# Two conditioned transformer blocks on one core: scores of the first head pairs laid out with keys on partitions, row maxima subtracted by a small diagonal product, LayerNorm moved off ScalarE

## The diff under test

In pair 0 of every chunk the query and key weights (and biases) change places on the host, so that the scores come with keys on partitions. The row maximum is then a VectorE reduction with `apply_transpose`, GpSimd spreads it into a diagonal form (`diag`), and eight products of a 32x32 block of ones with 32 rows of `diag` subtract it in PSUM, in place of the two products with the identity. ScalarE's exponential writes `probs_T` directly, and the VectorE transpose of that pair goes. Normalising leaves ScalarE: before attention VectorE does it with mean and rstd, before the MLP GpSimd does it with the negated mean, and the product of mean and rstd is no longer formed. On VectorE the first statistics stand ahead of the constants and of silu. The zero products become 8, 2 and 3 at the start (before: 11, 2 and 4) and 7 and 3 ahead of two named steps. PSUM banks for scores go to the slot that comes free first in the list, and the whole list is new.

```diff
-ON_PE = (0,)
+TURNED = ((0,), (0,))
+ON_PE = ()
+ON_POOL = (
+    (0, 0, 1), (0, 1, 1), (0, 2, 1), (0, 3, 1), (1, 0, 1), (1, 1, 1), (1, 2, 1), (1, 3, 1),
+)
...
+WARM = {
+    ('masked', 0, 0, 0): 7, ('turn_gate', 1, 2, 0): 3,
+}
...
-BUSY = (11, 2, 4)
+BUSY = (8, 2, 3)
...
 # gpsimd
-            def center(layer, c, part):
+            def hat(layer, c, part):
                 pool.wait_ge(neg_ready, nth("neg", layer, c, part))
                 pool.wait_ge(rstd_ready, nth("rstd", layer, c, part))
-                pool.tensor_tensor(mean_rstd[:, c], mean_neg[:, c], rstd[:, c], ALU.mult).then_inc(mean_ready, 1)
+                for t in range(CT):
+                    last = pool.tensor_scalar(x_hat[:, c, t], x_tok[:, CT * c + t], mean_neg[:, c, t:t + 1],
+                                              rstd[:, c, t:t + 1], ALU.add, ALU.mult)
+                last.then_inc(pool_hat_ready, 1)
+
+            def diagonal(layer, c, pair):
+                pool.wait_ge(max_ready, nth("max", layer, c, pair))
+                eye = vec[:, EYE0:EYE0 + QUAD]
+                pool.tensor_tensor(diag[:, c, pair].rearrange("p (n q) -> p n q", q=SEQ),
+                                   eye.unsqueeze(1).broadcast_to([P, PAIR * CT * HPG, SEQ]),
+                                   row_max[:, c, pair].unsqueeze(2).broadcast_to([P, PAIR * CT * HPG, SEQ]),
+                                   ALU.mult).then_inc(diag_ready, 1)
...
 # scalar
-            def hat(layer, c, part):
-                act.wait_ge(mean_ready, nth("center", layer, c, part))
-                for t in range(CT):
-                    last = act.activation(x_hat[:, c, t], x_tok[:, CT * c + t], ACT.Identity,
-                                          scale=rstd[:, c, t:t + 1], bias=mean_rstd[:, c, t:t + 1])
-                last.then_inc(hat_ready, 1)
...
+            def exp_turned(layer, c, pair):
+                act.wait_ge(shifted_ready, nth("shifted", layer, c, pair))
+                act.activation(probs_T[:, c, pair].rearrange("p (i n) -> p i n", i=PAIR), slot_of(layer, c, pair),
+                               ACT.Exp, scale=SCORE_SCALE[layer]).then_inc(turned_ready, 1)
...
 # vector
+            def hat(layer, c, part):
+                dve.wait_ge(rstd_ready, nth("rstd", layer, c, part))
+                for t in range(CT):
+                    last = dve.tensor_scalar(x_hat[:, c, t], x_tok[:, CT * c + t], mean_var[:, c, t, 0:1],
+                                             rstd[:, c, t:t + 1], ALU.subtract, ALU.mult)
+                last.then_inc(hat_ready, 1)
...
             def row_maximum(layer, c, pair):
                 dve.wait_ge(scores_ready, nth("scores", layer, c, pair))
+                if pair in TURNED[layer]:
+                    dve.tensor_reduce(row_max[:, c, pair].rearrange("p (i n) -> p i n", i=PAIR),
+                                      score_columns(layer, c, pair), AX_X, ALU.max,
+                                      apply_transpose=True, negate=True).then_inc(max_ready, 1)
...
 # tensor
+            def keep_warm(step, dst):
+                for _ in range(WARM.get(step, 0)):
+                    pe.matmul(dst[:, 0:P], idle[:], idle[:], start=True, stop=True)
...
             def shifted(layer, c, pair):
...
+                    pe.wait_ge(diag_ready, nth("diag", layer, c, pair))
+                    pe.wait_ge(quad_ready, 1)
+                    for i in range(PAIR):
+                        for b in range(SEQ_PER_TILE):
+                            rows = slice(QUAD * b, QUAD * (b + 1))
+                            last = pe.matmul(dst[rows, i], one_quad[rows], diag[rows, c, pair, CW * i:CW * (i + 1)],
+                                             start=False, stop=True, skip_group_check=True)
...
 # host
+    def exchange(layer, q, k):
+        masked, plain = k.copy(), q.copy()
+        for pair in TURNED[layer]:
+            turned = slice(PAIR * QUAD * pair, PAIR * QUAD * (pair + 1))
+            masked[..., turned], plain[..., turned] = q[..., turned], k[..., turned]
+        return masked, plain
```

Some of the places in the list, before and after (they sort the steps; the four numbers are the four chunks):

```diff
-        "stat": {0: (5.2, 6.19, 7.6, 7.2), 1: (25.55, 30.76, 35.95, 40.34)},
-        "turn_hat": {0: (7.78, 8.85, 14.56, 17.77), 1: (28.55, 34.6, 39.09, 43.34)},
-        "masked": {0: (9.78, 13.43, 16.9, 20.92)},
+        "stat": {0: (3.27, 5.66, 6.7, 7.08), 1: (22.25, 28.48, 33.41, 37.98)},
+        "turn_hat": {0: (5.83, 8.39, 11.97, 13.07), 1: (25.91, 31.94, 36.52, 41.19)},
+        "masked": {0: (7.96, 10.46, 15.31, 19.09)},
```

More of the change, by code:

```diff
@@ L40 @@
 IDENT0 = MASK0 + HPG
-BIAS0 = IDENT0 + P
+EYE0 = IDENT0 + P
+BIAS0 = EYE0 + QUAD
 B_ADA = (BIAS0, BIAS0 + 6)
@@ L80 @@
[L80 to L104, removed]
-    },
-    {
[L107 to L144, removed]
-    },
-)
@@ new lines @@
+        "silu": {0: (4.19,)},
+        "consts": {0: (3.65,)},
+        "zero": {0: (8.12,)},
+        "cond": {0: (5.07,), 1: (5.42,)},
+        "ada": {0: (6.04,), 1: (9.63,)},
+        "stat": {0: (3.27, 5.66, 6.7, 7.08), 1: (22.25, 28.48, 33.41, 37.98)},
+        "aggr": {0: (4.05, 6.22, 9.49, 7.98), 1: (23.49, 29.2, 34.13, 38.49)},
+        "rstd": {0: (4.39, 6.57, 10.25, 8.32), 1: (23.83, 29.55, 34.48, 38.84)},
+        "hat": {0: (5.14, 7.46, 10.99, 9.81)},
+        "turn_hat": {0: (5.83, 8.39, 11.97, 13.07), 1: (25.91, 31.94, 36.52, 41.19)},
@@ new lines @@
+        "mod": {0: (6.36, 9.15, 12.92, 13.86), 1: (27.19, 32.38, 37.04, 41.76)},
+        "shift": {0: (7.26, 9.67, 13.51, 14.38), 1: (27.71, 32.9, 37.56, 42.67)},
+        "masked": {0: (7.96, 10.46, 15.31, 19.09)},
+        "mask": {0: (8.6, 11.09, 15.95, 19.97)},
+        "plain": {0: (8.62, 12.64, 16.54, 21.57)},
+        "copy": {0: (10.04, 13.28, 17.39, 22.2)},
+        "v": {0: (10.02, 12.21, 21.12, 24.34)},
+        "copy_v": {0: (10.65, 12.84, 21.76, 24.98)},
+        "move_v": {0: (11.06, 13.56, 22.17, 25.39)},
@@ new lines @@
+        "scores": {0: (10.97, 14.71, 19.61, 24.88), 1: (11.38, 17.05, 20.52, 23.75)},
+        "max": {0: (11.69, 15.43, 20.68, 25.59), 1: (12.32, 17.93, 21.65, 24.99)},
+        "diag": {0: (12.51, 16.25, 21.49, 26.41)},
+        "shifted": {0: (13.76, 17.66, 22.79, 27.65)},
+        "exp_turned": {0: (14.86, 18.76, 23.94, 28.76)},
+        "sub": {1: (13.26, 18.66, 22.63, 26.59)},
+        "exp": {1: (13.99, 19.39, 23.36, 27.32)},
+        "turn": {1: (14.67, 20.07, 24.04, 29.34)},
+        "pv": {0: (15.84, 22.09, 26.63, 31.24)},
@@ new lines @@
+        "inv": {0: (16.67, 23.23, 27.53, 32.07)},
+        "norm": {0: (17.06, 23.63, 28.13, 33.06)},
+        "fold": {0: (17.59, 24.65, 28.86, 33.79)},
+        "proj": {0: (18.66, 25.48, 29.52, 35.65)},
+        "gate": {0: (19.29, 26.22, 30.15, 36.29), 1: (34.34, 39.4, 43.9, 50.08)},
+        "turn_gate": {0: (20.2, 27.33, 32.17, 36.86), 1: (35.42, 40.1, 47.61, 51.38)},
+        "res": {0: (21.31, 27.79, 32.72, 37.52), 1: (35.87, 40.65, 48.53, 51.83)},
+        "neg": {1: (23.98, 29.95, 34.71, 38.78)},
@@ new lines @@
+        "center": {1: (24.57, 30.29, 35.22, 39.58)},
+        "hat_pool": {1: (24.81, 30.52, 35.46, 39.82)},
+        "ff1": {0: (29.09, 34.56, 40.76, 44.99),
+                1: (28.65, 36.08, 39, 46.95),
+                2: (30.72, 34.13, 39.43, 46.51),
+                3: (29.95, 34.99, 40.33, 43.69)},
+        "gelu": {0: (31.35, 35.19, 41.39, 45.62),
+                 1: (30.57, 36.72, 39.63, 47.58),
+                 2: (31.74, 34.76, 40.07, 47.15),
+                 3: (30.96, 35.62, 40.96, 44.32)},
@@ new lines @@
+        "ff2": {0: (32.4, 37.27, 41.96, 48.14)},
+    },
+    {
+        "cond": {0: (9.65,), 1: (13.3,)},
+        "ada": {0: (10.33,), 1: (14.2,)},
+        "stat": {0: (36.66, 41.11, 48.99, 52.29), 1: (61.01, 68.77, 71.75, 74.19)},
+        "aggr": {0: (37.38, 41.62, 49.5, 53.01), 1: (62.25, 69.41, 72.55, 74.7)},
+        "rstd": {0: (38.14, 41.97, 49.84, 53.77), 1: (62.59, 69.75, 73.31, 75.19)},
+        "hat": {0: (38.88, 42.71, 51.06, 55.47)},
+        "turn_hat": {0: (39.87, 47.38, 52.05, 57.55), 1: (65.71, 71.76, 75.31, 77.4)},
+        "mod": {0: (40.31, 48.19, 52.67, 58), 1: (70.67, 72.2, 75.75, 77.98)},
+        "shift": {0: (40.83, 48.71, 53.19, 58.52), 1: (71.64, 72.72, 77.06, 78.5)},
+        "masked": {0: (41.53, 49.86, 55.09, 59.97)},
+        "mask": {0: (42.16, 50.5, 55.73, 60.6)},
+        "plain": {0: (44.12, 52.33, 54.66, 60.4)},
+        "copy": {0: (44.75, 52.96, 55.3, 62.26)},
+        "v": {0: (44.55, 51.61, 54.22, 59.53)},
+        "copy_v": {0: (45.18, 52.65, 54.85, 60.16)},
+        "move_v": {0: (45.59, 53.06, 55.56, 60.58)},
+        "scores": {0: (45.51, 53.62, 58.3, 62.88), 1: (45.91, 55.61, 58.7, 63.98)},
+        "max": {0: (46.23, 54.5, 59.44, 63.87), 1: (46.86, 56.33, 60.41, 64.9)},
+        "diag": {0: (47.04, 55.31, 60.26, 64.69)},
+        "shifted": {0: (50.38, 56.55, 61.62, 66.03)},
+        "exp_turned": {0: (52.15, 57.66, 63.16, 67.13)},
+        "sub": {1: (47.59, 57.33, 61.39, 65.76)},
+        "exp": {1: (49.6, 58.16, 62.58, 66.49)},
```

(151 more changed lines are left out.)

54 lines of the change are left out of this document (22 added, 32 removed).

## The computation

```python
cmod = silu(c) @ w_ada + b_ada                      # six vectors for each sequence
shift_msa, scale_msa, gate_msa, shift_mlp, scale_mlp, gate_mlp = split(cmod, 6)
h = ln(x) * (1 + scale_msa) + shift_msa
k, q, v = split(h @ w_qkv, 3)
w = softmax(einsum('bqhc,bkhc->bhqk', q / 8, k))
y = einsum('bhqk,bkhc->bqhc', w, v)
x = x + gate_msa * (y @ w_proj + b_proj)
h = ln(x) * (1 + scale_mlp) + shift_mlp
x = x + gate_mlp * (gelu(h @ w_mlp1 + b_mlp1) @ w_mlp2 + b_mlp2)
```

## The kernel as it stood

| | before |
|---|---|
| time, median of 3 runs | 99.66 us (99.08 to 100.53) |
| the profiled execution | 100.17 us, span 98.4 us |
| TensorE matmul busy | 82.0 us (83%) |
| VectorE busy | 69.8 us (71%) |
| ScalarE busy | 56.7 us (58%) |
| GpSimd busy | 26.4 us (27%) |
| granted TensorE clock | 1.00 |
| chain that ended last, by engine | PE 51%; DVE 20%; ACT 18%; issue 4%; POOL 3% |

### Profiler output for the unedited kernel

One profiled execution on the slowest core, in us unless ns is written; L12 is line 12 of the kernel. 1 busy time (PEld: TensorE's weight loads), 2 busy tenths in 40 slices (PEclk: granted clock), 3 DMA queues, 4 the chain that ended last, 5 costly groups with the idle time before them and its releaser, 6 DMA issues.

```text
span 98.4 us, 3356 instructions
## 1 busy us (share of the span) xinstructions
PE 82.0 (83%) x1362; PEld 63.2 (64%) x1362; DVE 69.8 (71%) x215; ACT 56.7 (58%) x126; POOL 26.4 (27%) x56
## 2 busy tenths in 40 slices
PE   5997789999977969999699996999566896876870
PEld 5996568687745647877585984678353674644540
DVE  5938208988997987797423979689588999975051
ACT  5104498867905396365897699693843483063700
POOL 7234900202012230545430152302030203254200
PEclk9999999999999999999999999999999999999999
DMA  2999101211111000000000011101011000011003
GB/s 60 340 309 352 48 0 51 57 25 33 37 45 25 0 0 7 0 0 0 0 7 0 7 53 36 31 0 50 16 33 37 3 7 0 0 60 53 0 0 107
DMA packets 3711, 4.65 MB, mean 47 GB/s; under 512 B 752, under 2 KB 3184, under 8 KB 3696
## 3 DMA queue, kind: packets, MB, share of 16 engines
q1 hardware_dynamic: 3552, 4.33, 14.4%
q10 hardware_dynamic: 144, 0.10, 0.4%
HBM read 2.73 MB, written 0.52 MB: 33 GB/s over the span
## 4 chain that ended last, share of the span: by engine, by line
PE 51%; DVE 20%; ACT 18%; issue 4%; POOL 3%; POOLq 1%
PE slot L665 10%; ACT masked_T L418 7%; PE work L636 6%; PE slot L602 6%; PE work L620 5%; PE slot L676 5%; PE work L722 5%; ACT x_hat L410 4%; PE work L730 4%; DVE probs_T L527 3%; PE work L690 3%; PE work L711 3%; PE work L612 3%; PE work L646 2%; POOL rstd L379 2%
## 5 line engine op out<-in xcount | busy, mean ns | idle before, releaser
L410 ACT ACTIVATE x_hat<-x_tok,mean_rstd,rstd 128x128 f32<-128x128 f32 x32 | 14.0, 487 | 10.5 <-POOL mean_rstd L385 10.5
L390 POOL TENSOR_TENSOR x_mod<-x_mod,ada 128x256 f32<-128x256 f32 x16 | 9.8, 614 | 35.5 <-DVE x_mod L506 35.5
L379 POOL TENSOR_TENSOR rstd<-mean_var,half_neg 128x2 f32<-128x2 f32 x16 | 11.2, 700 | 26.2 <-DVE mean_var L497 26.0
L514 DVE TENSOR_REDUCE row_max<-slot 128x16 f32<-128x512 f32 x16 | 10.7, 682 | 6.4 <-PE slot L665 6.4
L446 ACT ACTIVATE hidden<-work,vec 128x256 f32<-128x256 f32 x24 | 10.5, 471 | 7.7 <-PE work L722 7.6
L722 PE MATMUL work<-x_mod,w 128*128 128x256 f32 x48 | 13.2, 387 | 0.9 <-POOL x_mod L390 0.8
L527 DVE STREAM_TRANSPOSE probs_T<-probs 128x512 f32<-128x512 f32 x16 | 11.0, 699 | 2.2 <-ACT probs L441 1.4
L567 DVE SCALAR_TENSOR_TENSOR gated<-work,vec,ada 128x256 f32<-128x256 f32 x16 | 7.6, 474 | 6.4 <-PE work L730 5.4
L730 PE MATMUL work<-hidden,w 128*128 128x256 f32 x48 | 11.8, 385 | 0.3 <-ACT hidden L446 0.3
L665 PE MATMUL slot<-masked_T,plain_T 32*32 32x128 f32 x512 | 9.9, 273 | 1.7 <-ACT probs L437 1.6
L636 PE MATMUL work<-x_mod,w 128*128 128x256 f32 x32 | 9.5, 398 | 1.3 <-ACT masked_T L418 1.3
(11 more groups left out here) (54 smaller groups left out, 129.4 us busy)
## 6 DMA issues: line engine op xcount, KB each, us to landing
v_own<-v_tok SPq DMA_DIRECT2D x32, 36.0 KB, 1.9
w<-weights_dram SPq DMA_DIRECT2D x2, 384.0 KB, 4.6
w<-weights_dram SPq DMA_DIRECT2D x1, 576.0 KB, 5.5
x_tok<-x_dram SPq DMA_DIRECT2D x4, 128.0 KB, 3.6
out_dram<-x_tok SPq DMA_DIRECT2D x4, 128.0 KB, 1.7
w<-weights_dram SPq DMA_DIRECT2D x2, 192.0 KB, 4.9
w<-weights_dram SPq DMA_DIRECT2D x1, 320.0 KB, 6.3
vec<-vectors_dram ACTq DMA_DIRECT2D x1, 102.0 KB, 2.6
```

The costliest lines, as they stand in the source:

```text
L379: pool.tensor_tensor(rstd[:, c], mean_var[:, c, :, 1], half_neg[:], ALU.pow).then_inc(rstd_ready, 1)
L410: last = act.activation(x_hat[:, c, t], x_tok[:, CT * c + t], ACT.Identity, scale=rstd[:, c, t:t + 1], bias=mean_rstd[:, c, t:t + 1])
L514: dve.tensor_reduce(row_max[:, c, pair].rearrange("p (i n) -> p i n", i=PAIR), score_columns(layer, c, pair), AX_X, ALU.max, negate=pair i ...
```

## On the chip

Run time went down by 6.6%.

The kernel after takes 93.91 us (median of four runs, 92.84 to 94.48) against 100.09 us before: a ratio of 0.934, 95% interval 0.916 to 0.952. Times are medians of all executions of a kernel (before now has four); ratios and intervals leave out executions that fell into a slower state. The forecast was 95.7 us, 92.8 to 99.0.

A forecast was written before the change was run, and what follows sets the result against it. TensorE was taken to bound the kernel up to about 70 us, VectorE behind that, with chains at both ends. Gains of 2 + 1 + 1.5 - 0.5 = 4 us gave 95.7 us, 8 times in 10 between 92.8 and 99.0.

The forecast's parts named there:

- TensorE's own work stays the same: Whole kernel: eight 32-row products replace two full ones, costing the same if four run side by side; TensorE's work hardly shortens.
- The head: Kernel start: first weight product, at 10.94 us before, no longer waits for the second chunk's transpose; about 2 us earlier.
- The conditioning vectors: Head: ready by 8.19 us at the latest, first half a little earlier, they were to become the limit.
- VectorE's relief: VectorE loses eight transposes (5.6 us), takes back about 3 us of normalising; 1 us of net relief counted where it bounds.
- its own normalising: VectorE: normalising taken over from ScalarE, about 3 us, estimated from elementwise rows of twice the size.
- Shorter LayerNorm chains: Middle and end of the kernel: 1.5 us gained, since a second engine's hand-over goes.
- The charge of 0.5 us for GpSimd's diagonals: Eight diagonals, about 1.2 us each, between maximum and exponential; other chunks' products mostly fill that, so 0.5 us lost.
- The way to the other side: GpSimd delays eight times 0.5 us, serial small products some 2 us more TensorE: near 102 us; slower given 0.12.
- The sum: Whole kernel: head 2, VectorE 1, LayerNorm chains 1.5, less 0.5 for diagonals, gives 4 us of gain.

## Afterwards

### Why the prediction was right

**The main cause.** The time fell from 100.09 to 93.91 us because TensorE waits less: in the profiled executions it is busy 82.0 us in both kernels, idle 16.4 us before and 9.0 us after. Steps and order bring this only together. The new steps in the old list took 1.022 of the time before, and the new list with the old steps 1.095; together they take 0.934. Within the new program the largest single part is that normalising has left ScalarE: with it put back the kernel took 1.050, 11.6 points more (a point is a hundredth of the time before, about 1 us). Laying out the first pairs with keys on partitions ("turning") is worth 3.4 points: without it the kernel took 0.968.

**Why normalising on ScalarE costs so much there.** It stands in the same in-order queue as gelu. The next chunk's normalising waits for statistics and the reciprocal root, gelu of this chunk stands behind it, and TensorE waits for gelu. In the last layer gelu then started 3.98 us behind its input instead of 0.63; TensorE stood idle for 2.05 us, after which the granted clock was 0.58 and the following products took 3.65 us instead of 1.89. At the first gelu of layer 0 TensorE stood idle for 1.78 us in the same way. With the eight normalisings ahead of the MLP put back alone the kernel took 104.47 us (fastest execution 102.59), with the eight ahead of attention alone 99.85 us (fastest 96.14). Waits put into ScalarE's queue without the work gave 0.955, and the work without waits 0.980, that is 2.1 and 4.6 points; neither explains the 11.6. The rest is argued and not separated: wait, normalising and table load stand one behind the other, what needs the normalised tile waits with them, and slower products made up 4.2 of the 11.5 us by which the span grew. That ScalarE normalising would cost as much in a list that puts it behind gelu was not tried.

**That TensorE's own work stays the same** was right: all the 32-row products together took 8.7 us, the full ones 8.8 us.

**The head, counted at 2 us,** gave 1.3 us on the chain (10.94 to 9.60 us for the first weight product) and 1.5 us by the product's own start (9.43 us). The reason was right in its first half: the second chunk is out of the way. It was wrong in what limits the head then. The conditioning vectors do not: their first half was ready at 6.47 us, and chunk 0 was scaled and shifted by 8.51 us. TensorE was still at fourteen records of zero products until 9.60 us. Without that about 2.3 us would have been possible, by these rows; it was not tried.

**VectorE's relief, counted at 1 us,** was mis-sized at both ends. The transposes went as said (11.0 to 5.6 us), but its own normalising costs 5.9 us where about 3 were estimated from rows of twice the width: sixteen 128x128 steps at 0.37 us of busy time each, against 0.41 us (6.5 us for sixteen) for the 128x256 step that scales. Halving the width did not halve the time. The Trainium skill's page "VectorE: DVE Perf Modes", section "The TRN2 errata — SBUF-src ops pay a fixed extra latency per instruction", says that VectorE steps that read SBUF pay a fixed cost per instruction. The normalising rows go with that, but the two steps are different operations and the wider one reads PSUM, so no run here isolates it. VectorE's busy time fell only from 69.8 to 68.9 us. Turning was nevertheless worth 3.4 points: without it the stretch of layer 0 was 1.9 us longer and that of layer 1 1.2 us. It takes a step out of the chain from exponential to the product with v, which probably is the reason.

**Shorter LayerNorm chains, counted at 1.5 us for a hand-over less,** were the step that failed in its mechanism. The last such chain on the path before, and the last one after, from the end of the statistics to the end of normalising ahead of the MLP (start us, us, what):

```profile
86.10 0.18 DVE mean_var L497 x2
...
87.42 0.89 ACT x_hat L410 x2
```

```profile
80.38 0.26 DVE L538 BATCH_NORM_AGGREGATE mean_var<-stats 128x2 f32<-128x9 f32 x2
...
81.60 0.88 POOL L414 TENSOR_SCALAR x_hat<-x_tok,mean_neg,rstd 128x128 f32<-128x128 f32 x2 [0.18 <-POOL rstd L407]
```

The first takes 2.03 us (86.28 to 88.31), the second 1.84 (80.64 to 82.48): the hand-over is worth 0.2 us there. Ahead of attention, at the head, the same length fell from 2.0 to 1.5 us. What the move brought is a ScalarE queue without normalising in front of gelu, and a list that can use it.

**The charge of 0.5 us for GpSimd's diagonals** (1.05 us each, 1.2 estimated) was enough for this order, in which TensorE waits 0.0 us in front of the products that need them. It was not a property of the step: in the old list the same products wait 3.1 us.

**The way to the other side,** GpSimd late with the diagonals and small products one after another, near 102 us, came true in its first half where the new steps stand in the old list: 3.1 us of waiting for the diagonals, 102.68 us. The small products took 9.4 us there, against 8.7, so they did not run one after another. That the two times nearly agree is chance.

**The sum.** It gave 4 us of gain; 6.2 were measured. That it came so near is partly luck. Its terms were gains to be added to the kernel before, each step for itself. The runs show no such terms: the new list alone loses 9.5 points, the new steps alone lose 2.2, and the two single put-backs, 11.6 and 3.4 points, are more than twice the 6.6 points won. A head counted too high and a relief counted too low went together with a queue in front of gelu that the prediction did not see.

### What to carry to other kernels

Before a step is moved off an engine that is only half busy, look at what stands behind it in that engine's in-order queue: a wait at the head of the queue delays ready work, and the cost shows on another engine, here as TensorE waiting for gelu. A list of steps that is laid out for one set of steps says little about another set: take both apart, steps without the order and order without the steps, before giving the gain to either. Zero products that fill a wait stand in the same queue as the real ones; here they held the first weight product for 0.9 us after its input was complete. An estimate from wider rows needs a fixed part, or a row of the same width.

### What the runs showed of the hardware

The table load of ScalarE takes 1.28 us in every kernel here. It stands directly in front of the first gelu and is held up by whatever holds the queue: with waits for the reciprocal root added in front of it, it started 5.84 us after ScalarE had become free (at 80.04 us), where in the kernel after it followed the exponential at once (at 73.78 us). The Trainium skill's page "ScalarE: Activation LUTs", section "What ACT_TABLE_LOAD costs", gives about 1283 ns for the load, which agrees.

A VectorE maximum that also transposes its input took 697 ns for 128x512 out of PSUM, against 668 ns for the plain maximum in the same kernel, so taking the maximum that way added 29 ns a tile.
